# Attention weights that pass through DRAM: whole-chunk writes and reads by groups of 32 partitions

## What was changed

Each of the chunks 0 and 1 is written to DRAM in one transfer in place of four. `pt_dram` is laid out anew, so that both chunks lie side by side. The read waits for both writes and is then made in four transfers, one for each group of 32 partitions, each with both chunks. `pt_d` and `pt_e` become one buffer `pt`, in which a row has its two halves' entries in runs of 32. The stages in which the projection weights land at the start of the kernel follow the new layout, and `first_rows` moves behind all the reads of its pair.

```diff
@@ -53,10 +53,14 @@
     VW = 2 * P
+    PART = H * DH // TC
+    assert PART == VW
     TILES = 2 * TC
...
     BK = P // TC
+    TURN = TC * 2 * BK
+    RUN = 2 * TURN
     BC = 2
@@ -86,6 +90,7 @@
     LD_R = 9 * 16
+    READS = TC * 16
     SLOT, SHIFT = REGION // BLK, BLK.bit_length() - 1
@@ -172,13 +177,12 @@
         turned = sb("turned", [P, 2, TC, TC, 2, BK], stack=attn)
-        pt_d = sb("pt_d", [P, 2, TC, TC, 2, BK], stack=attn)
-        pt_e = sb("pt_e", [P, 2, TC, 2 * P], stack=attn)
+        pt = sb("pt", [P, TC, TC, TC, 2, BK], stack=attn)
         ctxt = sb("ctxt", [P, S], stack=attn)
...
-        stage = [turned[:, n].rearrange("p k j h r -> p (k j h r)") for n in range(2)]
-        stage.append(pt_e[:].rearrange("p h j q -> p (h j q)")[:, 0:H * DH])
+        stage = [turned[:, n].rearrange("p k j h r -> p k (j h r)") for n in range(2)]
+        stage.append(pt[:, :, 2].rearrange("p a j h r -> p a (j h r)"))
         scratch = shared[:, AHEAD + H * STRIP:]
@@ -187,7 +191,7 @@
         roll_dram = nc.dram_tensor("roll_dram", [H, ROLL], F32, kind="Internal").ap()
-        pt_dram = nc.dram_tensor("pt_dram", [2, 2, P, TC, TC * 2 * BK], F32, kind="Internal").ap()
+        pt_dram = nc.dram_tensor("pt_dram", [2, TC, BK, TC, RUN], F32, kind="Internal").ap()
         xs_dram = nc.dram_tensor("xs_dram", [NE * REGION + BLK, ROW], F32, kind="Internal").ap()
@@ -212,7 +216,7 @@
         early_rdy, first_rdy = sem("early_rdy"), sem("first_rdy")
-        tr_rdy, pt_wr, pt_rd = sem("tr_rdy"), [sem(f"pt_wr{v}") for v in range(2)], [sem(f"pt_rd{v}") for v in range(2)]
+        tr_rdy, pt_wr, pt_rd = sem("tr_rdy"), [sem(f"pt_wr{v}") for v in range(2)], sem("pt_rd")
         c_rdy, c_cp, o_rdy, res_rdy = (sem(n) for n in ("c_rdy", "c_cp", "o_rdy", "res_rdy"))
@@ -272,7 +276,11 @@
-        FIRST, OTHERS = slice(0, VW), slice(VW, H * DH)
+        FIRST, OTHERS = slice(0, 1), slice(1, TC)
+
+        def in_parts(w):
+
+            return w.rearrange("p (k e) -> p k e", k=TC)
@@ -787,7 +795,7 @@
             for n, w in enumerate((wk, wq, wv)):
-                sp.dma_start(stage[n], w).then_inc(ld_w[n], 16)
+                sp.dma_start(stage[n], w.rearrange("p (k e) -> p k e", k=TC)).then_inc(ld_w[n], 16)
@@ -819,20 +827,20 @@
                     if n >= 3:
-                        sp.wait_ge(pt_rd[v], 16 * (n - 2))
-                    for a in range(TC):
-                        sp.dma_start(pt_dram[n % 2, v].rearrange("(k c) a e -> a c k e", k=TC)[a],
-                                     turned[a * BK:(a + 1) * BK, v].rearrange("c k j h r -> c k (j h r)")).then_inc(pt_wr[v], 16)
+                        sp.wait_ge(pt_rd, READS * (n - 2))
+                    sp.dma_start(pt_dram[n % 2].rearrange("a c k e -> (a c) k e")[:, :, v * TURN:(v + 1) * TURN],
+                                 turned[:, v].rearrange("p k j h r -> p k (j h r)")).then_inc(pt_wr[v], 16)
                     if v == 0 and (b, i) == (LAST, NPR - 2):
...
                 for v in range(2):
-                    sp.wait_ge(pt_wr[v], 64 * n)
-                    sp.dma_start(pt_d[:, v].rearrange("p a j h r -> p (a j h r)"),
-                                 pt_dram[n % 2, v].rearrange("p a e -> p (a e)")).then_inc(pt_rd[v], 16)
-                    if v == 0 and (b, i) == (LAST, NPR - 2):
-                        first_rows()
+                    sp.wait_ge(pt_wr[v], 16 * n)
+                for k in range(TC):
+                    sp.dma_start(pt[k * BK:(k + 1) * BK, :, 0:2].rearrange("c a v j h r -> c a (v j h r)"),
+                                 pt_dram[n % 2, :, :, k, 0:2 * TURN].rearrange("a c e -> c a e")).then_inc(pt_rd, 16)
+                if (b, i) == (LAST, NPR - 2):
+                    first_rows()
@@ -1044,9 +1052,8 @@
                 act.wait_ge(t_rdy, (b * NPR + i) * 4 + 2 * (v - 2) + hh + 1)
-                act.activation(pt_e[:, hh, :, (v - 2) * P:(v - 1) * P], weights_bank(b, i, v, hh)[:].rearrange("p (j q) -> p j q", j=TC),
-                               ACT.Copy)\
-                    .then_inc(pt_cp, 1)
+                act.activation(pt[:, :, v, :, hh, :].rearrange("p a j r -> p j a r"),
+                               weights_bank(b, i, v, hh)[:].rearrange("p (j a r) -> p j a r", j=TC, a=TC), ACT.Copy).then_inc(pt_cp, 1)
@@ -1168,7 +1175,7 @@
             def weights_hi(n, cols):
-                act.activation(w_hi[n][:, cols], stage[n][:, cols], ACT.Copy).then_inc(w_hi_rdy, 1)
+                act.activation(in_parts(w_hi[n])[:, cols], stage[n][:, cols], ACT.Copy).then_inc(w_hi_rdy, 1)
@@ -1240,7 +1247,7 @@
                 if later_turn(b, i):
-                    dve.wait_ge(pt_wr[v], 64 * (b * NPR + i - 1))
+                    dve.wait_ge(pt_wr[v], 16 * (b * NPR + i - 1))
                 for hh in range(2):
@@ -1251,7 +1258,7 @@
                 n = LAST * NPR + NPR - 1
-                dve.wait_ge(pt_wr[v], 64 * (n - 1))
+                dve.wait_ge(pt_wr[v], 16 * (n - 1))
                 for hh in range(2):
@@ -1265,7 +1272,7 @@
                         dve.nop(nofuse=True)
-                    dve.tensor_copy(pt_d[:, v, :, :, hh, :].rearrange("p a j r -> p j a r"),
+                    dve.tensor_copy(pt[:, :, v, :, hh, :].rearrange("p a j r -> p j a r"),
                                     first_bank(v, hh)[:].rearrange("p (j a r) -> p j a r", j=TC, a=TC)).then_inc(tr_rdy, 1)
@@ -1290,7 +1297,8 @@
                 dve.wait_ge(w_hi_rdy, order)
-                dve.tensor_tensor(w_lo[n][:, cols], stage[n][:, cols], w_hi[n][:, cols].bitcast(F32), ALU.subtract)\
+                dve.tensor_tensor(in_parts(w_lo[n])[:, cols], stage[n][:, cols], in_parts(w_hi[n])[:, cols].bitcast(F32),
+                                  ALU.subtract)\
                     .then_inc(w_lo_rdy, 1)
@@ -1593,23 +1601,22 @@
                         pe.matmul(ps_a[DH * hh:DH * hh + DH, 2 * P:4 * P], v_sb[:, i // 2 % 2, j, col:col + DH],
-                                  pt_e[:, hh, j, :], start=(j == 0), stop=(j == TC - 1))
+                                  pt[:, :, 2:4, j, hh, :].rearrange("p a v r -> p v a r"), start=(j == 0), stop=(j == TC - 1))
...
                 last = n == NB * NPR - 1
-                src = turned if last else pt_d
+                src = turned[:] if last else pt[:, :, 0:2].rearrange("p a v j h r -> p v a j h r")
                 if last or n == 0:
...
                 else:
-                    for v in range(2):
-                        pe.wait_ge(pt_rd[v], 16 * n)
+                    pe.wait_ge(pt_rd, READS * n)
                 for j in range(TC):
...
                         mm = pe.matmul(ps_a[DH * hh:DH * hh + DH, 0:2 * P], v_sb[:, i // 2 % 2, j, col:col + DH],
-                                       src[:, :, :, j, hh, :].rearrange("p v a r -> p (v a) r"),
+                                       src[:, :, :, j, hh, :],
                                        start=(j == 0), stop=(j == TC - 1))
```

## The computation

```python
# x: 8 batches x 512 tokens x 128; 16 heads of 64
x = x + attention(layernorm(x))      # below
x = x + experts(layernorm(x))        # 16 experts, the best 4 per token

q, k, v = split_heads(h @ Wq), split_heads(h @ Wk), split_heads(h @ Wv)
scores = einsum('bhqd,bhkd->bhqk', q, k) + relative_position_bias
attn = softmax(scores, axis=-1)
ctx = einsum('bhqk,bhkd->bhqd', attn, v)
return merge_heads(ctx) @ Wo
```

## Where the time went without the edit

| what | value |
|---|---|
| median of three runs | 1074.29 us |
| the profiled execution's own time | 1076.61 us |
| its span | 1074.7 us |
| TensorE (PE) busy | 1038.4 us, 97% |
| VectorE (DVE) busy | 837.9 us, 78% |
| ScalarE (ACT) busy | 827.8 us, 77% |
| GpSimd (POOL) busy | 682.3 us, 63% |
| mean granted TensorE clock | 0.991 |
| moved by DMA | 188.61 MB, mean 175 GB/s; fastest of 40 slices 271 GB/s |
| writes `pt_dram<-turned` | 496 of 128 KB |
| reads `pt_d<-pt_dram` | 124 of 512 KB, median 4.6 us from issue to landing |
| share of the chain that ended last | PE 83%, DVE 6%, DMA 5%, issue 2% |

### Profiler output for the unedited kernel

The page is one execution under the profiler, slowest core; times in us unless marked ns, Lnnn a source line. Parts: engine busy times, 40 slices in busy tenths (PEclk is TensorE's granted clock), DMA queues, the critical chain, the costliest instruction groups (busy, mean ns, idle before and its releaser), DMA issues.

```text
span 1074.7 us, 26949 instructions
## 1 busy us (share of the span) xinstructions
PE 1038.4 (97%) x8345; PEld 845.1 (79%) x8346; DVE 837.9 (78%) x2610; ACT 827.8 (77%) x2040; POOL 682.3 (63%) x900
## 2 busy tenths in 40 slices
PE   8999999999999999999999999999899999999991
PEld 4777777777777777777777777777678999999991
DVE  6888889888888888888888889889747665456694
ACT  5888888887887888888878888788856667866660
POOL 3654456774777567477657756774766677666662
PEclk9999999999999999999999999999999999999996
DMA  7577666766676677567757766687832432222555
GB/s 211 154 207 199 177 192 177 219 186 171 196 227 186 174 217 200 160 191 222 201 164 216 207 171 180 190 259 243 271 114 70 151 90 83 84 75 78 188 163 157
DMA packets 135192, 188.61 MB, mean 175 GB/s; under 512 B 18599, under 2 KB 108464, under 8 KB 135056
## 3 DMA queue, kind: packets, MB, share of 16 engines
q1 hardware_dynamic: 126352, 170.01, 55.4%
q0 software_dynamic: 8704, 16.93, 4.6%
HBM read 100.52 MB, written 87.39 MB: 175 GB/s over the span
## 4 chain that ended last, share of the span: by engine, by line
PE 83%; DVE 6%; DMA 5%; issue 2%; SPq 1%; POOL 1%; ACT 1%; DVEq 0%; POOLq 0%; ACTq 0%
PE bank L1542 15%; PE bank L1724 12%; PE bank L1611 10%; PE bank L1556 9%; PE bank L1595 9%; PE bank L1622 4%; PE bank L1493 4%; PE bank L1495 3%; PE bank L1494 3%; PE bank L1708 3%; PE bank L1710 3%; PE bank L1709 3%; DMA pt_d<-pt_dram 3%; DVE shared L1226 2%; DMA pt_dram<-turned 2%
## 5 line engine op out<-in xcount | busy, mean ns | idle before, releaser
L973 POOL TENSOR_SCALAR shared<-shared,rinv 128x512 f32<-128x512 f32 x512 | 350.2, 695 | 247.3 <-DVE rinv L1232 245.4
L1041 ACT ACTIVATE shared<-shared,nmax 128x512 f32<-128x512 f32 x512 | 368.3, 732 | 73.2 <-DVE nmax L1226 73.2
L1226 DVE CUSTOM_DVE_ANT_0 shared<-bank,shared 128x512 f32<-128x512 f32 x512 | 330.2, 683 | 87.3 <-issue 32.8
L1008 POOL DMA_INDIRECT y_dram<-yb,home x144 | 157.0, 1090 | 79.1 <-issue 57.1
L1248 DVE STREAM_TRANSPOSE turned<-shared 128x512 f32<-128x512 f32 x248 | 160.9, 687 | 0.0
L1047 ACT ACTIVATE pt_e<-bank 128x512 f32<-128x512 f32 x256 | 144.8, 595 | 19.0 <-PE bank L1556 18.9
L393 POOL DMA_INDIRECT xs_dram<-copies,slot x128 | 134.3, 1049 | 39.1 <-issue 25.1
L1724 PE MATMUL bank<-shared,act_h 128*128 x1152 | 141.8, 277 | 1.2 <-DVE yb L1391 0.9
L1724 PEld LDWEIGHTS bank<-shared,act_h 128*128 128x128 f32 x1152 | 135.8, 193 | 2.0 <-issue 1.7
L1556 PE MATMUL bank<-idn,shared 128*128 128x128 f32 x1024 | 136.9, 276 | 0.5 <-DVE nmax L1226 0.4
L1556 PEld LDWEIGHTS bank<-idn,shared 128*128 128x128 f32 x1024 | 112.8, 141 | 23.9 <-issue 14.8
(11 more groups left out here) (229 smaller groups left out, 1873.7 us busy)
## 6 DMA issues: line engine op xcount, KB each, us to landing
pt_dram<-turned SPq DMA_DIRECT2D x496, 128.0 KB
pt_d<-pt_dram SPq DMA_DIRECT2D x124, 512.0 KB, 4.6
xb<-xs_dram SPq DMA_DIRECT2D x64, 130.0 KB, 2.1
shared<-in_experts SPq DMA_DIRECT2D x16, 514.0 KB
yk_sb<-y_dram SPq DMA_DIRECT2D x32, 256.0 KB, 5.6
shared<-roll_dram SPq DMA_DIRECT2D x4, 768.0 KB, 8.2
y_dram<-yb,home POOLq DMA_INDIRECT x144, 2.7
xs_dram<-pad_sb SPq DMA_DIRECT2D x17, 130.0 KB, 1.9
```

Of the source, the lines that this page charges most:

```text
L973: pool.tensor_scalar(tile, tile, rinv[:, 2 * v + hh:2 * v + hh + 1], 1.0, ALU.mult, ALU.mult)\
L1008: pool.indirect_dma_start(y_dram, bass.IndirectOffsetOnAxis(ap=home[:, j, c:c + 1], axis=0), yb[:, j, c, :], None, bounds_check=last_row, ...
L1041: act.activation(prob[:, v, hh, :], prob[:, v, hh, :], ACT.Exp, bias=nmax[:, n:n + 1], scale=-1.0, accum_out=rsum[:, n:n + 1]).then_inc(ex ...
L1226: dve.tensor_tensor_reduce(prob[:, v, hh, :], score_bank(v, hh)[:], strips[:, 2 * i + hh, v * P:v * P + S], -1.0, BIG, ALU.add, ALU.min, n ...
```

## Timing with the edit

Change in run time: +4.6%.

The changed kernel takes 1124.34 us (median; 1119.64 to 1129.75). The ratio to the kernel before, which took 1075.11 us beside it, is 1.0461, with a 95% interval of 1.0427 to 1.0494: slower by about 49 us. The profiled execution has a span of 1121.7 us against 1074.7 us.

A forecast was written before the change was run, and what follows sets the result against it. The prediction took TensorE, busy 97% of the span, to bound the kernel. It added 6 us for six pairs and 2 us for pairs with little slack to 1074.3 us, giving 1082 us, range 1068 to 1108.

The forecast's parts named there:

- The change can win about 5 us at most: TensorE's waits for the first two query chunks' DRAM round trip: six, 5.2 us in all, cap the gain.
- The single write lands about 1 us sooner: Second chunk's write: three of four issues, roughly 0.4 us each, go, so it lands perhaps 1 us sooner.
- Holding all reads back until both writes land makes them 1.9 to 2.3 us longer: Reads after both writes: 1 MB instead of 512 KB follows, the second 512 KB adding 1.9 to 2.3 us.
- Narrow transfers might overlap well, and the kernel be faster: Reads of 32 partitions overlap, the write lands much sooner, five waits vanish: 1069 us; chance of faster 0.22.
- Net, the weights arrive about 1 us later: Round trip through DRAM per pair of heads: earlier write and longer reads together delay the weights about 1 us.
- Six pairs pay 6 us, and a few with little slack 2 us: TensorE's waits for the later weights: +6 us in the six waiting pairs, +2 us in some with little slack.
- The prediction's alternative: If nearly all pairs have under 1 us of slack, each pays about half a microsecond: near 1105 us.
- ScalarE's copy in runs of 32 and the longer weight load at the start: zero: ScalarE's copy in runs of 32 and one longer weight load at the kernel's start were counted as zero.

The follow-up runs named there:

- the one with four read packets at a time: The changed kernel with its four reads cut by groups of 32 queries, each filling all 128 partitions; 1418.31 us, ratio 1.317.

## Afterwards

### Why the prediction had the direction right and the size wrong

**The main cause.** The forecast was 1082 us, with 1068 to 1108 as the range; 1124.3 us was measured, 16 us above its upper end. The changed kernel is slower because its reads are narrow and all start only after both writes have landed: 1 MB then passes in four transfers that each fill 32 partitions, in a burst of 5.88 us, and the weights arrive 1.6 us later (9.16 against 7.55 us from the first write packet of the second of the two query chunks to the last read packet). That is more than half of the pairs can hide: TensorE waits for the round trip in 31 of 62 pairs, 38.5 us in all, where it waited in six, 5.2 us. Neither half does it alone. With only the wait added to the kernel before, it took 1081.4 us against 1075 us; with only the reads narrowed, 1079.5 us; with both, and nothing else of the change, 1120.3 us, nearly the 1124.3 us of the whole change. With the wait and four reads that each fill all 128 partitions it took 1096.2 us. So of the 45 us, in this order, the wait has some 6, four reads in place of two with rows of half the length 15, and the narrowness, at rows of 4 KB in place of 2 KB, the last 24. What the whole change has beyond that nearly cancels in the round trip: its single write takes 1.65 in place of 2.42 us, its reads 5.88 in place of 5.08 us.

**How the two work together.** Wide, 1 MB passes in 3.62 us, 290 GB/s, which hides a gap of 1.5 us without packets between write and reads; narrow, the same gap is followed by 5.08 us, 206 GB/s, where the mean packet of 4 KB takes 289 ns in place of 185 ns and the four reads land one after the other, 1.2 us apart. Where each read follows its own write, the first chunk's packets run right behind the second write's (the gap is -0.3 us), and their slowness is covered. By the Trainium skill, "SBUF — State Buffer", section on the DMA port swizzle, partitions 0 to 31 reach 8 of the 16 ports on SBUF's DMA side, with about 218 GB/s at most; 206 and 178 GB/s (5.88 us) in the narrow bursts agree, while no run here shows the ports themselves.

Point by point:

- *The change can win about 5 us at most, since TensorE waits only six times for the round trip.* No variant that was run came out faster, so no run shows whether the 5 us could have been won.
- *The single write lands about 1 us sooner.* Right: its packets take 1.65 in place of 2.58 us. With the write cut into four again the changed kernel took 1179.4 us, so this part is worth 55 us there. What it would give the kernel before, without the new reads, wasn't run.
- *Holding all reads back until both writes land makes them 1.9 to 2.3 us longer, at 230 to 270 GB/s for the second 512 KB.* Wrong as a mechanism. For wide reads it costs nothing in the round trip: 7.58 against 7.55 us with the wait alone. There both reads pass at 290 GB/s, and in a pair for which TensorE waited the last one landed 4.93 us after its issue, where in such a pair before the change it took 4.76 us. With narrow reads the rate fell below the assumed one, to 178 GB/s in the changed kernel.
- *Narrow transfers might overlap well, and the kernel be faster.* They land in turn, 1.2 us for each 256 KB, where wide reads of that size took 0.7 to 1.0 us. Their lower rate was given no price in the sum, and at 24 of 45 us it is the largest term.
- *Net, the weights arrive about 1 us later.* 1.6 us was measured.
- *Six pairs pay 6 us, and a few with little slack 2 us.* This is the step that broke the forecast of 1082 us. The trace before showed that most pairs had no wait, and the prediction took that for room. There was little: TensorE stands idle for the reads in 31 pairs in place of six, for 1.2 us each, and next to not at all in the other half. In all, 1.6 us more of round trip cost 49 us, less 5 us for the experts' first rows, over 62 pairs: 0.7 us for each on average, so about half of it was covered. The prediction's alternative, that nearly all pairs pay half a microsecond and the time is near 1105 us, came nearer, but fewer pairs paid, each of them more, and it was still 19 us too low.
- *Nothing for what the stalls do to TensorE.* Missing: 8.4 us of the 47 us are the same 8345 matmuls taking longer, while the mean granted clock of TensorE fell from 0.991 to 0.984. In the changed kernel, after a stretch in which TensorE was busy for 2.2 of 4 us, the granted clock of the next 12 us was 0.86, with the engine busy for 11.65 of them; for 3.2 us of these it was 0.50, which is 1.2 in place of 2.4 GHz. Not all of the 8.4 us need come from such stalls: in the first 20 us, before any round trip, the clock was 0.91 after the change and 1.00 before. In the table below the columns are the stretch, its length, busy us of each engine with instructions, the clock, the DMA share and GB/s.

```profile
295.00:307.00 12.00, 12.00 (x97) 9.60 (x96) 10.42 (x31) 10.22 (x26) 8.68 (x12) 1.00 0.61 162
307.00:311.00 4.00, 2.20 (x18) 1.06 (x16) 3.02 (x8) 3.66 (x11) 2.47 (x4) 1.00 1.03 236
311.00:323.00 12.00, 11.65 (x78) 8.71 (x80) 6.54 (x22) 6.63 (x16) 6.84 (x11) 0.86 0.73 202
311.90:315.10 3.20, 3.20 (x16) 1.66 (x14) 0.00 (x0) 0.45 (x1) 2.70 (x4) 0.50 0.84 300
```

- *Moving the experts' first rows behind all reads: not priced.* TensorE waited 5.2 us for them, and 4.7 us in the kernel with the wait alone, so it is the wait ahead of the reads, more than the move, that delays them.
- *ScalarE's copy in runs of 32 and the longer weight load at the start: zero.* Right. The copy takes 595 ns before (L1047) and after (L1055):

```profile
L1047 ACT ACTIVATE pt_e<-bank 128x512 f32<-128x512 f32 x256 | 144.8, 595 | 19.0 <-PE bank L1556 18.9
L1055 ACT ACTIVATE pt<-bank 128x512 f32<-128x512 f32 x256 | 144.9, 595 | 19.2 <-PE bank L1564 19.1
```

The first weights' load landed without a wait that shows in the sum: the first matmul of the weighted values is at 34.5 us after the change and at 36.8 us before.

### What to carry to other kernels

Six short waits don't say how much room the other pairs have: before a round trip is lengthened, take the time from the landing of the data to its use in a few pairs without a wait, and forecast by that. The number and size of the transfers are only a part of it (15 of 45 us here); ask too how many partitions one transfer fills, how many of its packets are under way at a time, and whether they can follow right behind others. Here the good half of the change (one write per chunk) and the bad half (narrow reads behind a common wait) came together, and it pays to measure the halves apart.

### What the runs showed of the hardware

- Packets of transfers that fill only 32 partitions take longer than those of transfers that fill 128: behind the wait for both writes, 4 KB took 289 ns with four narrow reads against 185 ns with two wide ones, from the same layout in DRAM; 2 KB took 150 ns in the changed kernel against 100 ns with four wide reads, where the layout in DRAM differs too.
- Four reads that each fill 32 partitions landed one after the other, 1.2 us apart for 256 KB each, though together they fill all 128; four wide reads of 256 KB landed 0.7 to 1.0 us apart.
- A read from DRAM whose outermost dimension has size 4 kept four packets under way at a time: 512 packets of 92 ns in 11.75 us, and the kernel took 1418.3 us.
- Between the last packet of a write and the first packet of a read that waits for it lie 1.4 to 1.5 us without packets on that path, in all kernels with the wait on both writes but the one with four read packets at a time, where it was 2.18 us.
- The time to issue one transfer depends on its shape. The write of 128 KB takes a median of 439 ns in the old layout and 601 ns in the new one, the single write of 512 KB 519 ns. Why the new layout's is longer wasn't looked into. The three rows are of the kernel with the wait alone, of the changed kernel with writes in four, and of the changed kernel (min, median and longest ns):

```profile
L824 SPq DMA_DIRECT2D pt_dram<-turned x496: 302/439/1557, 31.5 to 768.6; - x166
```

```profile
L832 SPq DMA_DIRECT2D pt_dram<-turned x496: 549/601/2027, 33.7 to 873.0; - x166
```

```profile
L831 SPq DMA_DIRECT2D pt_dram<-turned x124: 513/519/603, 31.6 to 811.7; - x124
```
